# Ordering the expert tiles by the time at which token tiles fill them, and combining token tiles one by one from expert tile 28 on

## What was changed

An expert tile is now listed in the order in which the token tiles fill it (first part, 17 tiles, from the first 15 token tiles) or first touch it (second part, 40 tiles). By a bound that holds for any routing, token tile t needs only the first `done(t)` expert tiles. Its combination is placed at least two or three expert tiles behind that: t = 0 at expert tile 28, 1 at 30, 2 at 32, 3 to 18 at 33 to 48, and 19 to 22 at 50, 52, 54 and 56. Token tiles 23 and 24 come after the last expert tile. The list is built by a scan of new tiles over token tiles and experts, and spread over the partitions by two small matmuls. The scatter of token tiles 20 to 24 moves from expert tiles 7 to 11 to expert tiles 4 to 8, and the clearing of rows behind the last token of each expert from tiles 12 to 15 to tiles 9 to 12.

```diff
-MTA = (2 * NA * P - E * (P - 1) - 1) // P + 1
+MTA = 17
 MT = 2 * NT + E - 1
 MTB = MT - MTA
-DONE = 2 * NA + E
...
+        def done(t):
+            touched, filled = 2 * (t + 1) + E - 1, max(0, 2 * (t + 1) - E + 1)
+            return MTA + touched - min(MTA, filled)
+
+        combined_at = {}
+        place_of = 0
+        for t in range(NT):
+            place_of = max(place_of + 1, done(t) + (2 if t < 18 else 3))
+            if place_of < MT:
+                combined_at[place_of] = t
+        C0 = min(combined_at) // U * U
+        rows_at_tile = {0: 17, 1: 18, 2: 19, 4: 20, 5: 21, 6: 22, 7: 23, 8: 24}
...
                 def load_outputs(t):
+                    for j in range(U):
+                        sp.wait_ge(s_ys[j], 16 * stored_before(done(t), j))
+                    if t > 1:
+                        sp.wait_ge(s_sum, t - 1)
+                    sp.sem_inc(s_held, 1)
                     sp.dma_start(y_in[:, t % 2, :], moe_tiles[t]).then_inc(s_yi[t % 2], 16)
...
                     load(tile + 4)
-                    if tile == 40:
-                        for j in range(U):
-                            sp.wait_ge(s_ys[j], 16 * stored_before(DONE, j))
+                    if tile + 1 == min(combined_at):
                         load_outputs(0)
                         load_outputs(1)
-                    t = tile - 42
-                    if t >= 0:
-                        if t + 2 < NA:
-                            sp.wait_ge(s_sum, t + 1)
+                    if tile in combined_at:
+                        t = combined_at[tile]
+                        store_rows(t)
+                        if t + 2 < NT:
                             load_outputs(t + 2)
-                        store_rows(t)
-
-                sp.wait_ge(s_sum, NA)
-                for j in range(U):
-                    sp.wait_ge(s_ys[j], 16 * stored_before(MT, j))
-                for k in range(NT - NA):
-                    sp.dma_start(y_last[k], moe_tiles[NA + k]).then_inc(s_yt[k], 16)
-                for k in range(1, NT - NA, 2):
-                    sp.wait_ge(s_fin, NA + k + 1)
-                    sp.dma_start(out_tiles[NA + k], o_last[:, k, :]).then_inc(s_outb, 16)
+                for t in range(len(combined_at), NT):
+                    store_rows(t)
...
+                def spread_list(part, n):
+                    pe.wait_ge(s_li, part + 1)
+                    for w in range(2):
+                        last = pe.matmul(ps[:, F_PS, P + 64 * w:P + 64 * w + n], listed[:, w:w + 1].to_broadcast([P, P]),
+                                         ident[:, 0:n], start=True, stop=True)
+                    last.then_inc(s_lp, 1)
...
+                def new_tiles(n, more):
+                    then(dve.tensor_scalar(tiles_i[:, 0:n, :], cum[:, 0:n, :], float(more), None, ALU.add))
+                    then(dve.tensor_scalar(tiles_i[:, 0:n, :], tiles_i[:, 0:n, :], 7, None, ALU.arith_shift_right))
+                    then(dve.tensor_copy(tiles_f[:, 0:n, :], tiles_i[:, 0:n, :]))
+                    dve.tensor_copy(new_tile[:, 0, :], tiles_f[:, 0, :])
+                    then(dve.tensor_tensor(new_tile[:, 1:n, :], tiles_f[:, 1:n, :], tiles_f[:, 0:n - 1, :], ALU.subtract))
...
                     if tile + 1 < MT:
                         bias(tile + 1, (tile + 1) % U, (tile + 1) // U)
-                    if t >= 0:
-                        combine(t, t % 2, t // 2 + 1, t // 2 if t > 1 else None, o_out[:, t % 2, :])
+                    if tile in combined_at:
+                        combine_tile(combined_at[tile])
                     outputs(tile, tile % U, tile // U)
                     if tile + 1 < MT:
                         hidden(tile + 1)
-                for k in range(NT - NA):
-                    combine_last(k)
+                for t in range(len(combined_at), NT):
+                    combine_tile(t)
```

More of the change, by code:

```diff
@@ L28 @@
 SLOTS = E * RT * P
-SEG = 3 * E
 NB = 4
 NH = 3
-MTA = (2 * NA * P - E * (P - 1) - 1) // P + 1
+MTA = 17
 MT = 2 * NT + E - 1
 MTB = MT - MTA
-DONE = 2 * NA + E
 U = 3
@@ L467, in cross_attention_and_routed_ffn @@
         t_in = ctx_sb
-        y_last = [w1_sb[:, k, :] for k in range(E)] + [y_in[:, j, :] for j in range(2)]
-        o_last = w2_sb[:, :, :].rearrange("p e (h d) -> p (e h) d", d=D)
         again = sb("again", [P, NH, W])
@@ L506, in cross_attention_and_routed_ffn @@
         carry = sb("carry", [P, E, G])
-        iota_k = sb("iota_k", [P, E, RT])
-        iota_j = sb("iota_j", [P, MT])
         iota_c = sb("iota_c", [P, E])
[L510 to L522, removed]
+        cum = sb("cum", [P, NT, E])
+        tiles_i = sb("tiles_i", [P, NT, E], i32)
+        tiles_f = sb("tiles_f", [P, NT, E])
+        new_tile = sb("new_tile", [P, NT, E])
+        rank = sb("rank", [P, NT, E])
+        all_ones = sb("all_ones", [P, NT * E])
+        weighed = sb("weighed", [P, NT, E])
+        listed_e = sb("listed_e", [P, E])
+        iota_x = sb("iota_x", [P, E])
+        iota_p1 = sb("iota_p1", [P, 1])
+        listed = sb("listed", [P, 2])
         hT4 = sb("hT4", [P, HC, P])
@@ L549, in cross_attention_and_routed_ffn @@
         s_tl = sem("tile_lists_ready")
+        s_li = sem("listed_tiles_ready")
+        s_lp = sem("lists_in_psum_3")
         s_sh = sem("shifts_ready")
@@ L569, in cross_attention_and_routed_ffn @@
         s_yi = [sem("expert_outputs_loaded_0"), sem("expert_outputs_loaded_1")]
-        s_yt = [sem(f"last_expert_outputs_loaded_{k}") for k in range(NT - NA)]
         s_sum = sem("expert_outputs_added")
@@ L573, in cross_attention_and_routed_ffn @@
         s_out = [sem("rows_stored_0"), sem("rows_stored_1")]
-        s_outb = sem("last_rows_stored")
         x_tiles = x.rearrange("(t p) d -> t p d", p=P)
@@ L719, in _ @@
                     load(tile + 4)
-                    if tile == 40:
-                        for j in range(U):
-                            sp.wait_ge(s_ys[j], 16 * stored_before(DONE, j))
+                    if tile + 1 == min(combined_at):
                         load_outputs(0)
                         load_outputs(1)
-                    t = tile - 42
-                    if t >= 0:
-                        if t + 2 < NA:
-                            sp.wait_ge(s_sum, t + 1)
+                    if tile in combined_at:
+                        t = combined_at[tile]
+                        store_rows(t)
+                        if t + 2 < NT:
                             load_outputs(t + 2)
-                        store_rows(t)
-                sp.wait_ge(s_sum, NA)
-                for j in range(U):
-                    sp.wait_ge(s_ys[j], 16 * stored_before(MT, j))
-                for k in range(NT - NA):
-                    sp.dma_start(y_last[k], moe_tiles[NA + k]).then_inc(s_yt[k], 16)
-                for k in range(1, NT - NA, 2):
-                    sp.wait_ge(s_fin, NA + k + 1)
-                    sp.dma_start(out_tiles[NA + k], o_last[:, k, :]).then_inc(s_outb, 16)
+                for t in range(len(combined_at), NT):
+                    store_rows(t)
                 for j in range(2):
-                    sp.wait_ge(s_out[j], 16 * stored_rows(NA, j))
-                sp.wait_ge(s_outb, 16 * (NT - NA))
+                    sp.wait_ge(s_out[j], 16 * stored_rows(NT, j))
                 sp.sem_inc(s_held, 1)
@@ L810, in _ @@
                           allow_small_or_imprecise_dtypes=True)
-                pool.iota(iota_k[:, :, :], pattern=[[0, E], [P, RT]], base=0, channel_multiplier=0,
+                pool.iota(iota_x[:, :], pattern=[[1, E]], base=0, channel_multiplier=0,
                           allow_small_or_imprecise_dtypes=True)
-                pool.iota(iota_j[:, :], pattern=[[1, MT]], base=0, channel_multiplier=0,
+                pool.iota(iota_p1[:, :], pattern=[[0, 1]], base=1, channel_multiplier=1,
                           allow_small_or_imprecise_dtypes=True)
-                pool.iota(iota_c[:, :], pattern=[[RT, E]], base=0, channel_multiplier=0,
+                pool.iota(iota_c[:, :], pattern=[[RT, E]], base=-1 - E * RT, channel_multiplier=0,
                           allow_small_or_imprecise_dtypes=True)
@@ L820, in _ @@
                           allow_small_or_imprecise_dtypes=True)
-                pool.memset(firsts[:, SEG:SEG + 1], float(4 * E * RT))
-                pool.memset(one_e[:, :], 1.0)
+                pool.memset(all_ones[:, :], 1.0)
                 pool.memset(so_far[:, :], 0.0)
-                pool.memset(steps_e[:, :], 1.0)
                 pool.memset(carry[:, :, :], 1.0).then_inc(s_c3, 1)
                 pool.wait_ge(s_c3, 1)
-                pool.memset(steps_e[:, E - 1:E], float(1 - E))
-                pool.memset(steps_e[:, 2 * E - 1:2 * E], float(1 - E))
-                pool.memset(steps_e[:, SEG - 1:SEG], 0.0)
                 pool.memset(carry[:, :, 0:1], 0.0).then_inc(s_c3, 1)
@@ L855, in clear_rows @@
```

(135 more changed lines are left out.)

## The program it belongs to

```python
x = x + xattn(layernorm(x), ctx, ctx, mask, ...)           # 16 heads of 32
# routed layer: 8 experts, 2 per token, 512 -> 256 -> 512
xt = layernorm(x).reshape(-1, 512)                         # 3200 tokens
gates = softmax(xt @ gate_w)
topk_g, topk_i = top_k(gates, 2)
tok_w = topk_g.sum(-1)
h = gelu(einsum('nd,edh->enh', xt, w1) + b1[:, None, :])
y = einsum('enh,ehd->end', h, w2) + b2[:, None, :]
out = einsum('end,ne,n->nd', y, sel, tok_w)                # sel: is e one of the two
x = x + out
```

## The kernel as it stood

| | |
|---|---|
| median of 3 runs | 1029.94 us |
| the profiled execution's own time / its span | 1032.63 us / 1031.1 us |
| TensorE matmul busy | 961.0 us (93%) |
| VectorE busy | 693.2 us (67%) |
| ScalarE busy | 459.9 us (45%) |
| GpSimd busy | 220.6 us (21%) |
| DMA moved | 129.84 MB, mean 126 GB/s |
| shares of the chain that ended last | PE 77%, DVE 3%, issue 2%, DMA 2%, ACT 2% |

### One profiled run, no edit

One profiled execution on the slowest core, in us unless ns is written; L12 is line 12 of the kernel. 1 busy time (PEld: TensorE's weight loads), 2 busy tenths in 40 slices (PEclk: granted clock), 3 DMA queues, 4 the chain that ended last, 5 costly groups with the idle time before them and its releaser, 6 DMA issues.

```text
span 1031.1 us, 25063 instructions
## 1 busy us (share of the span) xinstructions
PE 961.0 (93%) x6906; PEld 671.7 (65%) x6907; DVE 693.2 (67%) x1577; ACT 459.9 (45%) x1857; POOL 220.6 (21%) x309
## 2 busy tenths in 40 slices
PE   4999979999999999999999987999879999999990
PEld 2566557777777777777777744666556667667650
DVE  3573127888888888888898855666745644335775
ACT  1233225776667766677666752244432332222210
POOL 1001001111111111111111113156524652222220
PEclk9899988999999999999999998999979999999995
DMA  9621023445122221222212133566335663336978
GB/s 210 183 65 32 1 64 117 141 156 171 56 64 59 62 63 55 65 56 64 63 55 65 46 129 113 172 214 200 128 115 184 212 218 123 129 132 190 298 256 310
DMA packets 59931, 129.84 MB, mean 126 GB/s; under 512 B 12449, under 2 KB 23457, under 8 KB 59282
## 3 DMA queue, kind: packets, MB, share of 16 engines
q1 hardware_dynamic: 46706, 91.43, 30.3%
q0 software_dynamic: 12464, 36.64, 9.7%
q10 hardware_dynamic: 720, 1.31, 0.3%
HBM read 86.17 MB, written 45.01 MB: 127 GB/s over the span
## 4 chain that ended last, share of the span: by engine, by line
PE 77%; DVE 3%; issue 2%; DMA 2%; ACT 2%; SPq 0%; DVEq 0%; ACTq 0%; POOL 0%; POOLq 0%
PE ps L884 14%; PE ps L892 13%; PE ps L1071 10%; PE ps L1086 9%; PE ps L919 8%; PE ps L1011 7%; PE ps L908 4%; PE ps L929 4%; PE ps L1061 2%; PE ps L938 2%; PE ps L1020 1%; PE ps L1079 1%; DMA a_in<-moe_dram 1%; PE ps L1002 1%; PE ps L1029 1%
## 5 line engine op out<-in xcount | busy, mean ns | idle before, releaser
L1155 ACT ACTIVATE a_all<-s_all,m_neg 100x121 f32 (+1 forms) x624 | 237.3, 382 | 54.1 <-DVE m_neg L1298 54.1
L884 PE MATMUL ps<-ctx_sb,shared 128*128 128x121 f32 x1248 | 164.4, 282 | 2.9 <-issue 2.9
L884 PEld LDWEIGHTS ps<-ctx_sb,shared 128*128 128x128 f32 x1248 | 152.9, 197 | 4.1 <-issue 4.0
L892 PE MATMUL ps<-shared,ctx_sb 128*121 128x512 f32 x312 | 145.2, 608 | 0.0
L1155 ACT ACTIVATION_READ_ACCUMULATOR a_all<-s_all,m_neg (+1 forms) x624 | 116.8, 187 | 0.0
L1287 DVE COPY aT<-ps 121x400 f32<-121x400 f32 x156 | 85.9, 570 | 43.3 <-DVE o_norm L1366 28.2
L1232 ACT ACTIVATE oT<-ps 128x512 f32<-128x512 f32 x57 | 34.0, 597 | 176.7 <-PE ps L1061 174.3
L1071 PE MATMUL ps<-w_sb,oT 128*128 x456 | 111.8, 389 | 0.8 <-ACT oT L1232 0.8
L1086 PE MATMUL ps<-w_sb,hT 128*128 x228 | 107.5, 594 | 1.9 <-DVE hT L1578 1.9
L1281 DVE TENSOR_TENSOR s_all<-ps,mask_add 100x484 f32 (+1 forms) x156 | 98.1, 651 | 0.3 <-PE ps L908 0.3
L919 PE MATMUL ps<-ident,a_all 100*121 100x100 f32 x624 | 94.2, 284 | 3.8 <-ACT a_all L1155 3.6
(11 more groups left out here) (229 smaller groups left out, 1270.6 us busy)
## 6 DMA issues: line engine op xcount, KB each, us to landing
ctx_sb<-ctx_tiles SPq DMA_DIRECT2D x78, 242.0 KB, 2.5
ctx_sb<-sent_dram SPq DMA_DIRECT2D x57, 257.0 KB, 2.8
a_in<-moe_dram SPq DMA_DIRECT2D x17, 512.0 KB, 4.9
w_sb<-w SPq DMA_DIRECT2D x16, 512.0 KB, 4.4
attn_dram<-o_norm POOLq DMA_DIRECT2D x39, 200.0 KB, 2.5
x_in<-x SPq DMA_DIRECT2D x8, 800.0 KB
a_in<-attn_dram SPq DMA_DIRECT2D x25, 256.0 KB, 4.2
x_res<-x SPq DMA_DIRECT2D x25, 256.0 KB, 2.9
```

The source lines that it names most:

```text
L884: last = pe.matmul(ps[:, KPS, c * KW:(c + 1) * KW], wk_sb[:, k, c * P:(c + 1) * P], keys_in[:, k, :], start=(k == 0), stop=(k == DC - 1))
L892: last = pe.matmul(ps[0:KW, VPS, :], vals_in[:, k, :], wv_sb[:, k, :], start=(k == 0), stop=(k == DC - 1))
L1155: last = act.activation(a_all[:, k, :], s_all[:, i % 2, k, :], ACT.Exp, bias=m_neg[:, k:k + 1], accum_out=l_tile[:, i % 2, k:k + 1])
```

## Timing with the edit

About level: a run takes 0.36% less time than it did.

The changed kernel takes 1024.37 us, the median of seven runs (1024.05 to 1026.79); the kernel before, in as many runs beside it, takes 1028.68 us. The ratio is 0.9964, with a 95% interval of 0.9951 to 0.9977: faster by about 4 us, a third of what was forecast.

What follows compares the result with a forecast made beforehand. TensorE was taken to set the pace of an expert stage of unchanged length; 14.2 us off the tail, less a stall of 1 to 4 us and up to 1 us, gave net about 12 us: 1018 us, range 1013.5 to 1023.

Steps and rivals of the forecast that it cites:

- The tail: After the last output scatter: one token tile's load and combination remain instead of ten, ending near 1016.9 instead of 1031.1, 14.2 us less.
- The place of the stall: Token load of expert tile 33, queued behind the third combination load, which waits at expert tile 28 for tile 29's store.
- the failed step: Size of the one stall at the token load of expert tile 33: estimated at 1 to 4 us.
- the sum: Whole kernel: 14.2 us saved in the tail, some given back by queue waits, net about 12 us.
- The start of the second list: Expert stage, where the second list begins at tile 17 instead of 23: up to 1 us given back.
- The rival: Queue waits hold up all 23 combined steps by 0.8 us: 18 us back against 14.2 saved, 1034 us; chance of slower 0.03.

## Looking back

### Why the prediction was right about the direction and wrong about the size

**The measured outcome** is 4 us less (ratio 0.9964, 0.9951 to 0.9977), where about 12 us less were forecast. Its cause: the tail after the last expert tile lost 14.1 us, and the expert stage took 8.1 us back, because the queue that loads tokens for TensorE now stops to wait for stored outputs. With nothing changed but the order of two loads, so that the token load of expert tile 33 is issued ahead of the waiting load, the kernel took 1021.17 us (ratio 0.9927). With the first three combinations at expert tiles 30, 31 and 32 instead of 28, 30 and 32 it took 1018.9 us (ratio 0.9905); with the late combination loads also issued behind a token load, 1017.12 us (ratio 0.9881), and the stage was within 0.29 us of its length before. So the give-back was shown by taking it away.

**The tail was right.** The forecast was one load, one combination and the end of the span behind the last scatter, 14.2 us less. The trace has 10.60 us from the last scatter to the end against 24.67, 14.07 us less. That the sum fits to 0.1 us is partly luck: the one load was issued 2.6 us after the scatter instead of 2.2 and took longer than assumed (4.15 us from issue at 1017.21 to the first addition at 1021.36, against 3.5), and the end of the span came 2.4 us after the combination instead of 3.4.

**The place of the stall was right.** The forecast named the token load of expert tile 33, behind the load of the third combination that waits for expert tile 29 to be stored. That is where TensorE waits.

**Its size was the failed step.** The estimate was one stall of 1 to 4 us, and 2 us in the sum; the step, from the scatter of tile 30 to that of tile 31, took 6.1 us more, 10.22 instead of 4.11. At its usual pace of 4.1 us a tile TensorE would have begun the transposes of tile 33 at 900.9; it began at 905.42, 4.5 us later. Tile 29's outputs were scattered at 896.70, the load that waits for them was issued at 900.39, and the token load 1.14 us behind it took 3.9 us, not the median 2.8. The wait that the trace shows is 3.65 us, because the matmuls ahead of it had ended 0.9 us late; with the load landing when it did, that cost nothing more.

What the sum put at nothing is the clock. TensorE's granted clock is 1.00 before the stall, 0.97 from 901.0 to 905.4, while TensorE is idle for most of the time, and 0.60 from 905.4 to 909.4, when it works again: part of that time at 1.2 instead of 2.4 GHz. The four transposes took 1.12 instead of 0.60 us and the down product 3.01 instead of 1.88, and the transposes of the next tile came 5.70 us later (911.12) instead of 4.10, the other 1.6 us of the 6.1.

The profile of the kernel before allowed a part of this. A scatter took 3.2 us to land and a token load 2.8, and TensorE began the transposes of tile 33 4.2 us after the scatter of tile 29 at 896.52:

```profile
moe_dram<-hn,idx_dst POOLq DMA_INDIRECT x57, 3.2
```

```profile
900.71 0.60 PE L1061 MATMUL ps<-ident,ctx_sb 128*128 128x128 f32 x4
```

From these the delay is estimated at 1.8 us, and at 2.9 with the 1.14 us that, in the changed kernel's trace, lie between the issue of the waiting load and that of the token load. In the changed kernel the scatter's outputs were waited for 3.7 us and the token load took 3.9, which makes the 4.5. Why these two took longer was not separated by a run; for the token load, the 512 KB load just ahead of it is the likely cause.

**A second stall was not forecast.** From expert tile 48 on, every second tile is followed by a combination load that waits for a tile just computed. The token load of tile 53, issued at 986.26 behind such a load, took 4.3 us, TensorE waited 0.91 us for it, and the steps of tiles 51 and 52 were 1.8 us longer together. The forecast worked out one place and gave these loads no term. The two stalls, 6.1 and 1.8 us, make up all but 0.2 us of the 8.1 that the stage took back.

**The start of the second list cost nothing in the net.** Up to 1 us was allowed for it. TensorE does wait 1.5 us for a token load at tile 17, and the step of tile 15 takes 5.85 instead of 4.11 us; but the tiles up to 14 had gone 1.7 us faster by then, and at tile 30 the two kernels are 0.19 us apart. The list arithmetic and the row scatters were both changed there, and no run tells which of them made those tiles faster.

**The rival had the mechanism and not the extent.** It held that the queue's waits could hold up every one of the 23 combined steps by 0.8 us, 18 us in all. The waits did cost time, but at few steps: from the scatter of tile 31 to that of tile 50 the changed kernel took 78.57 us and the kernel before 77.96, 0.6 us more over 19 steps. Nor did the added bytes by themselves slow TensorE: between 940 and 960 us, at a DMA share of 0.95 and 311 GB/s, it was busy for 20.00 of 20 us. With the first three combinations later and the late loads behind token loads the share was 0.96 between 900 and 920 us, and TensorE still busy for 20.00 of 20 us.

**How the wait works.** SyncE issues in program order, so a wait stands in front of everything behind it: between 892.89 and 900.39 it issued nothing, though the token buffer that tile 33 uses had been read for the last time at 892.2. The Trainium skill says, in "DMA: Bandwidth & Descriptors", section "Anatomy of one DMA — SWDGE (gpsimd) path", that DMA engines do not wait on semaphores and that any such wait happens on the issuing sequencer before dispatch. The trace agrees for SyncE's queue: in those 7.5 us no token load started. When the same load had to wait for one more expert tile to be stored, TensorE's wait grew from 3.65 to 8.67 us and the kernel took 1028.52 us (ratio 0.9994, 0.9979 to 1.0009): one wait in the wrong place, one step longer, left no gain that is clear of the noise.

### What to carry to other kernels

When work is moved from a tail into a loop, check each wait that moves with it against the queue that carries it: write down when the wait ends, what is issued behind it, and when that is needed. If the wait can end later than that, put the time-critical load ahead of it, or place the work so late that the wait ends in time for what stands behind it; a few lines of placement and order were worth 8.5 us here, against the 4 that the change itself brought. Price a stall of TensorE with the slower clock that follows it.

### What the runs showed of the hardware that was not expected

A wait of TensorE of 3.65 us was followed by eight matmuls that took 1.65 us more than usual, with the granted clock at 0.60 in the 4.0 us after the wait. In the kernel whose third combination load waits for one expert tile more, TensorE waited 8.67 us, and the clock was 0.50, the level of 1.2 GHz, over the next 4.8 us. Its rows (stretch, length, busy time and instructions of PE, PEld, DVE, ACT and POOL, granted clock, DMA share, GB/s):

```profile
896.00:904.60 8.60, 0.00 (x0) 0.00 (x0) 0.42 (x1) 0.00 (x0) 0.69 (x1) 0.70 0.63 164
904.60:909.40 4.80, 4.76 (x11) 2.59 (x12) 0.09 (x1) 0.98 (x3) 0.00 (x0) 0.50 0.50 199
```

The stages ahead of the expert tiles are the same in the changed kernel and in the four kernels made from it, and yet the first output scatter came at 767.18 to 772.44 us in the five traces. That spread of 5.3 us is larger than the change's own gain of 4 us, which is why the length of the expert stage is counted here from the first output scatter. What makes the spread stays open.
